# A Mamba mixer and a routed FFN in one kernel: contiguous one-hot tables, later transposes, earlier first weights, and up weights split in two pieces

### Which function is being tuned?

```python
def step(state, xs):                       # the scan, 4 batches of 512 steps, state 512 x 16 each
    d_t, B_t, C_t, u_t = xs
    dA = jnp.exp(d_t[..., None] * A)
    state = state * dA + (d_t * u_t)[..., None] * B_t[:, None, :]
    y_t = jnp.einsum('ben,bn->be', state, C_t)
...
x = x + L0_xattn_ref(ctx_1024, layernorm(x), ...)    # y = (scan + D * u) * silu(z)
...
cw = combine_weights(xt, gate_w)           # 2 of 4 groups, then 4 of 16 experts for each token
for e in range(16):
    a = swiglu(xt @ expert_up_w[e].T)      # 512 -> 2 * 352
    out = out + cw[:, e:e + 1] * (a @ expert_down_w[e].T)
out = out + swiglu(xt @ shared_up_w.T) @ shared_down_w.T     # 2048 tokens of 512
```

### What was edited?

The one-hot tables are stored with the 64 slots outside, so that the inversion reads both operands contiguously. TensorE transposes the rows of block n+2 after the up matmuls of n+1 instead of before, and ScalarE copies them at the end of its turn. The copy of the gather's indices moves from GpSimd to the start of VectorE's turn (`point`). The up weights are split in two pieces instead of four. The first expert's weights and rows are loaded in the last batch, into memory that this batch no longer uses; the order of work behind the scan changes with it. At the start and in the scan small loads, the first norm and the tables of ScalarE are reordered.

```diff
 INVERT_AT = 10
 WS = 64.0
+SPLITS = 2
+EXP_LN = "natural_log_exp_and_others"
 IC = [(c * P, min(P, I - c * P)) for c in range(-(-I // P))]
...
+        def part_of(k):
+            return slice(k * (KT // SPLITS), (k + 1) * (KT // SPLITS))
...
             sp.dma_start(inp_w[:], in_projT).then_inc(inp_in, 16)
-            for dst, src in ((xp_w[:], x_projT), (dt_w[:], dt_projT), (taps[:], conv_w),
-                             (cbias[:], conv_b), (dtbias[:], dt_b), (alog[:], A_log), (Dcol[:], D),
-                             (gate_w[:], gateT)):
+            for dst, src in ((taps[:], conv_w), (cbias[:], conv_b), (alog[:], A_log), (Dcol[:], D)):
+                sp.dma_start(dst, src).then_inc(cw_in, 16)
+            for dst, src in ((xp_w[:], x_projT), (dt_w[:], dt_projT), (dtbias[:], dt_b), (gate_w[:], gateT)):
                 sp.dma_start(dst, src).then_inc(w_in, 16)
...
-                wait(sp, up_lo, b.wn * KT - KT)
-                sp.dma_start(up_raw[:, b.s], upT[bass.ds(e, 1)].squeeze(0)).then_inc(up_in[b.s], 16)
+                wait(sp, up_lo, b.wn * SPLITS - SPLITS)
+                sp.dma_start(up_raw[b.s][:], upT[bass.ds(e, 1)].squeeze(0)).then_inc(up_in[b.s], 16)
...
-            scan_over(sp)
+            sp.wait_ge(dA_ready, DS * ET * (NB - 1))
+            sp.wait_ge(dbu_ready, 8 * ET * (NB - 1))
+            sp.wait_ge(sum_done, DS * ET * (NB - 1))
             load_up(blk(0), E)
-            store_x2(NB - 1)
-
+            load_dn(blk(0), E)
             sp.wait_ge(row_stored[0], 16 * LC)
             load_xg(blk(0))
+            scan_over(sp)
+            store_x2(NB - 1)
+
             load_xg(blk(2))
-            load_dn(blk(0), E)
             for c in range(LC):
                 store_row(LC * (NB - 1) + c, c % 2)
             load_up(blk(1), E + 1)
...
             def gather(b):
 
-                if isinstance(b.n, int) and b.n == NSB:
-                    pool.wait_ge(slots_ready, 1)
                 pool.wait_ge(tr_done, b.q - b.bt_prev)
-                pool.tensor_copy(source[:, b.s, 0:b.bt], tok_of[:, bass.ds(b.m - BT * NSB, b.bt)]).then_inc(source_ok, 1)
                 pool.wait_ge(source_ok, b.n - (NSB - 1))
                 pool.sem_inc(gather_turns, 1)
                 for t in range(b.bt):
-                    pool.indirect_dma_start(out=xg[:, b.s, t, :].bitcast(U32), out_offset=None,
+                    pool.indirect_dma_start(out=xg[b.s][:, t, :].bitcast(U32), out_offset=None,
                                             in_=rows_dram[:, :],
                                             in_offset=bass.IndirectOffsetOnAxis(ap=source[:, b.s, t:t + 1], axis=0)
                                             ).then_inc(xg_in[b.s], 16)
...
+            act.preload_act_table_set(EXP_LN)
             act.dma_start(ctxs[:], ctxT[0]).then_inc(ctx_in, 16)
             act.dma_start(xs[:, 0], x[0]).then_inc(x_in, 16)
-            act.wait_ge(w_in, 16 * 8)
+            act.wait_ge(cw_in, 16 * 4)
...
                     if b + 1 < NB:
                         if e == 0 and last(q):
                             silu_u(b + 1)
+                            act.preload_act_table_set(EXP_LN)
...
                         if e == 3 and q == 2:
                             silu_z(b + 1)
+                            act.preload_act_table_set(EXP_LN)
...
@@ -811,11 +822,15 @@
 
             for e in range(ET):
                 conv_in(0, e, 2)
-                if e:
+                if 0 < e < ET - 1:
                     silu_first(e - 1)
+            silu_z(0, range(0, 2))
+            silu_first(ET - 2)
+            silu_z(0, range(2, ET))
             silu_first(ET - 1)
-            silu_z(0)
             copy_xdbl(0)
+            act.preload_act_table_set(EXP_LN)
+            act.wait_ge(w_in, 16 * 4)
             step_in(0, 0, 2)
             step_exp(0, 0, 1)
...
                 split = after is not None and after.new_w
                 if nxt.new_w:
                     hi_dn(nxt)
-                if after is not None and after.turned:
-                    take_xT(after)
                 if split:
                     hi_up(after, 0)
                 for c in range(NC):
                     silu(nxt, c)
-                    if split:
-                        hi_up(after, c + 1)
+                    if split and c == 1:
+                        hi_up(after, 1)
                     hi_a(nxt, c)
+                if after is not None and after.turned:
+                    take_xT(after)
 
 
             scan_over(act)
+            for k in range(SPLITS):
+                hi_up(blk(0), k)
+            take_xT(blk(0))
+            hi_dn(blk(0))
             for c in range(LC):
-                hi_up(blk(0), c)
                 high(NB - 1, c, 2)
                 copy_xnT(NB - 1, c, 2)
 
-            take_xT(blk(0))
             act.wait_ge(shifted, 1)
             act.activation(r_exp[:], r_exp[:], ACT.Exp).then_inc(exp_ready, 1)
-            hi_dn(blk(0))
-            for k in range(KT):
+            for k in range(SPLITS):
                 hi_up(blk(1), k)
             for c in range(NC):
                 silu(blk(0), c)
...
-            for c in range(LC):
-                turn_y(NB - 1, c, 2)
-            for c in range(LC):
-                turn_xn(NB - 1, c, 2)
-                if c:
-                    gate(NB - 1, c - 1, 2)
-            gate(NB - 1, LC - 1, 2)
-
...
             def turn(cur, nxt, after):
+                if nxt:
+                    up(nxt)
                 if after is not None and after.turned:
                     turn_xg(after)
-                if nxt:
-                    up(nxt)
                 down(cur)
 
+            for c in range(LC):
+                turn_y(NB - 1, c, 2)
             scan_over(pe)
             pe.wait_ge(route_const, 2)
             turn_xg(blk(0))
             up(blk(0))
+            for c in range(LC):
+                turn_xn(NB - 1, c, 2)
+                if c:
+                    gate(NB - 1, c - 1, 2)
+            gate(NB - 1, LC - 1, 2)
...
                     pe.wait_ge(split_ready, 1)
                     pe.wait_ge(rank_read, 1)
-                    values = in_tile[:].rearrange("p v a k -> p (v a) k")
+                    values = in_tile[:].rearrange("p k v a -> p k (v a)")
                     for k in range(KTN):
-                        mm = pe.matmul(pr[:, 0:NV * MAXT], in_line[:, :, k], values[:, :, k], start=(k == 0),
+                        mm = pe.matmul(pr[:, 0:NV * MAXT], in_line[:, k, :], values[:, k, :], start=(k == 0),
                                        stop=(k == KTN - 1))
...
+            def point(b):
+
+                dve.wait_ge(tr_done, b.q - b.bt_prev)
+                dve.tensor_copy(source[:, b.s, 0:b.bt], tok_of[:, bass.ds(b.m - BT * NSB, b.bt)]).then_inc(source_ok, 1)
...
             def turn(cur, nxt, after):
+                if after is not None and after.routed:
+                    point(after)
                 if nxt:
                     split = after is not None and after.new_w
                     if nxt.new_w:
@@ -1309,8 +1331,8 @@
                         lo_up(after, 0)
                     for c in range(NC):
                         gate_up(nxt, c)
-                        if split:
-                            lo_up(after, c + 1)
+                        if split and c == 1:
+                            lo_up(after, 1)
                         lo_a(nxt, c)
                 weigh_y(cur)
 
@@ -1318,13 +1340,13 @@
             gated(4 * NB - 1)
...
             for c in range(LC):
                 add_x(NB - 1, c, 2)
+                if c < SPLITS:
+                    lo_up(blk(0), c)
             dve.wait_ge(x2_ready, NT)
             moments(NB - 1)
             norm_scale(2 * NB - 1)
             for c in range(LC):
                 low(NB - 1, c, 2)
-
-                lo_up(blk(0), c)
             keep_logits(NB - 1, yp[1])
 
...
             def route_tiles():
 
-                link(dve.tensor_tensor(in_tile[:, 0], rows3(count_up[:, 0:MAXT], KTN), cols3(tile_of[:], MAXT),
+                link(dve.tensor_tensor(in_tile[:, :, 0], cols3(count_up[:, 0:MAXT], KTN), rows3(tile_of[:], MAXT),
                                        ALU.is_equal))
 
             def route_lines(half):
 
-                lines = slice(half * (P // 2), (half + 1) * (P // 2))
-                dve.tensor_tensor(in_line[:, lines], rows3(count_up[:, lines], KTN), cols3(line_of[:], P // 2),
-                                  ALU.is_equal)
+                some = slice(half * (KTN // 2), (half + 1) * (KTN // 2))
+                dve.tensor_tensor(in_line[:, some], cols3(count_up[:], KTN // 2), rows3(line_of[:, some], P), ALU.is_equal)
 
             def route_token():
-                dve.tensor_tensor(in_tile[:, 1], in_tile[:, 0], cols3(t_kt[:], MAXT), ALU.mult)
+                dve.tensor_tensor(in_tile[:, :, 1], in_tile[:, :, 0], rows3(t_kt[:], MAXT), ALU.mult)
 
             def route_weight(v):
```

(94 more changed lines are left out.)

### Where does the old version spend its time?

One profiled execution on the slowest core, in us unless ns is written; L12 is line 12 of the kernel. 1 busy time (PEld: TensorE's weight loads), 2 busy tenths in 40 slices (PEclk: granted clock), 3 DMA queues, 4 the chain that ended last, 5 costly groups with the idle time before them and its releaser, 6 DMA issues.

```text
span 1428.7 us, 23191 instructions
## 1 busy us (share of the span) xinstructions
PE 1200.1 (84%) x7363; PEld 729.2 (51%) x7363; DVE 1076.9 (75%) x1742; ACT 742.4 (52%) x1213; POOL 700.1 (49%) x431
## 2 busy tenths in 40 slices
PE   5777777777776776599999999999998898898985
PEld 1212222222221232277774478777776777677763
DVE  3789998999999999767871147667767776777773
ACT  5644734474457353352221036666666676666662
POOL 0656664566466856302441046555554544444442
PEclk8789898989798999879997699999999999999998
DMA  3500410142014200333462048888898998889873
GB/s 112 234 17 0 176 75 31 59 169 82 31 45 163 101 30 0 129 127 60 74 182 30 0 75 252 252 258 249 243 264 252 280 268 268 260 272 277 264 248 45
DMA packets 56568, 212.61 MB, mean 149 GB/s; under 512 B 7728, under 2 KB 7856, under 8 KB 45504
## 3 DMA queue, kind: packets, MB, share of 16 engines
q1 hardware_dynamic: 33920, 160.53, 32.8%
q0 software_dynamic: 22304, 49.82, 16.8%
q10 hardware_dynamic: 288, 1.57, 0.3%
HBM read 173.62 MB, written 38.27 MB: 148 GB/s over the span
## 4 chain that ended last, share of the span: by engine, by line
PE 43%; DVE 22%; issue 13%; DMA 12%; ACT 5%; POOL 2%; DVEq 2%; POOLq 0%; ACTq 0%; SPq 0%
PE pu L1054 21%; DVE dA L1198 11%; PE py L1067 8%; DMA out<-yb,dest 7%; PE yp L992 5%; DVE hc L1207 4%; DMA xg<-rows_dram,source 4%; PE pr L1106 3%; DVE u L1153 2%; PE tp L1076 2%; POOL out L659 2%; DVE stat L1135 1%; PE pp L912 1%; DVE yb L1300 1%; ACT dA L773 1%
## 5 line engine op out<-in xcount | busy, mean ns | idle before, releaser
L1054 PE MATMUL pu<-xT,up_hl 128*128 128x256 f16 (+3 forms) x4608 | 460.9, 263 | 1.4 <-ACT xT L859 1.3
L992 PE MATMUL yp<-hc,ident 128*128 128x512 f32 x512 | 315.4, 718 | 151.3 <-DVE hc L1207 151.0
L1054 PEld LDWEIGHTS pu<-xT,up_hl 128*128 128x128 f16 (+1 forms) x4608 | 422.0, 108 | 32.7 <-issue 2.6
L659 POOL DMA_INDIRECT out<-yb,dest x111 | 225.2, 2029 | 419.6 <-DVE yb L1300 348.9
L577 POOL TENSOR_TENSOR dBu<-du,Bb 128x1024 f32<-128x1024 f32 x128 | 300.9, 2352 | 188.4 <-DVE dA L1198 188.1
L1198 DVE TENSOR_TENSOR_SCAN dA<-dA,dBu 128x512 f32<-128x512 f32 x256 | 310.5, 1218 | 38.1 <-ACT dA L773 37.9
L992 PEld LDWEIGHTS yp<-hc,ident 128*128 128x128 f32 x512 | 88.1, 210 | 358.8 <-DVE hc L1207 345.5
L773 ACT ACTIVATE dA<-delta,negA 128x512 f32<-128x512 f32 x256 | 171.1, 686 | 143.0 <-DVE hc L1207 142.5
L1067 PE MATMUL py<-dn_hl,a_hl 128*128 128x512 f16 (+1 forms) x999 | 226.2, 379 | 0.0
L1269 DVE SCALAR_TENSOR_TENSOR up_hl<-up_raw,up_hl 128x704 f16<-128x704 f32 x200 | 177.5, 889 | 61.6 <-ACT up_hl L833 61.2
L1207 DVE TENSOR_TENSOR hc<-dA,Cb 128x512 f32<-128x512 f32 x256 | 170.9, 673 | 0.0
(11 more groups left out here) (175 smaller groups left out, 867.1 us busy)
## 6 DMA issues: line engine op xcount, KB each, us to landing
up_raw<-in_upT SPq DMA_DIRECT2D x50, 1408.0 KB, 6.3
dn_raw<-in_downA SPq DMA_DIRECT2D x50, 512.0 KB, 5.5
Bb<-bc_dram SPq DMA_DIRECT2D x16, 1024.0 KB, 4.7
Cb<-bc_dram SPq DMA_DIRECT2D x16, 1024.0 KB, 4.7
dn_raw<-in_downB SPq DMA_DIRECT2D x50, 192.0 KB, 6.4
out<-xs SPq DMA_DIRECT2D x16, 256.0 KB, 2.0
rows_dram<-row SPq DMA_DIRECT2D x16, 256.0 KB, 2.1
xg<-rows_dram SPq DMA_DIRECT2D x8, 512.0 KB, 4.5
```

The source lines that it names most:

```text
L659: pool.indirect_dma_start(out=out[:, :], out_offset=bass.IndirectOffsetOnAxis(ap=dest[:, b.s, t:t + 1], axis=0), in_=yb[:, b.s, t, :], in_ ...
L992: pe.matmul(yp[n % 2][:], ident[:], hc[:, r, :], start=False, stop=False, skip_group_check=True).then_inc(sum_done, 1)
L1054: mm = pe.matmul(pu[c][0:m, half * TB:half * TB + b.w], up_hl[:, b.s, w, k, half * I + at:half * I + at + m], xT[:, b.x, v * KT + k, 0:b.w ...
```

### How fast was the old version?

| what | value |
|---|---|
| time, median of 3 | 1431.91 us (1427.72 to 1432.3) |
| the profiled execution's own time | 1430.46 us, span 1428.7 us |
| busy: TensorE, VectorE, ScalarE, GpSimd | 84%, 75%, 52%, 49% |
| last product of the scan's output ends | 592.57 us |
| first expert's up weights, issue to landing | 592.65 us, 7.37 us long |
| first up matmuls of the FFN start, second block's | 618.52 us, 629.83 us |
| granted clock of TensorE from 750 to 800 us, from 850 to 1050 us | 0.70, 1.00 |

### What happened to the run time?

Change in run time: +6.6%.

The changed kernel takes 1525.13 us (1521.49 to 1531.79, four runs) against 1432.11 us; the ratio is 1.0659 (95% interval 1.0614 to 1.0705). The profiled execution has a span of 1524.9 us.

What follows compares the result with a forecast made beforehand. TensorE was taken to set the pace after the scan, standing still only for gathered rows in pairs. Losses of 22 + 53 less gains of 48 were given as about +25 us: 1455 us, range 1390 to 1490; slower 0.69.

Steps and rivals of the forecast that it cites:

- the matmuls of the pairs: Pairs of a two-tile and a one-tile block: without waits, about 19.1 us of TensorE matmuls each.
- the start: Scan and first expert: weights already there save perhaps 8 us, fewer function tables and the earlier start some 10.
- the shared blocks: Shared experts' blocks after the scan: TensorE's matmuls run back to back; the sum held no term for them.
- The turns of two-tile blocks: Routed two-tile turns: rows land 9.6 us in, needed after 8; 12.65 us grows by about 1.5, 22 over 15.
- The pairs of a two-tile and a one-tile block: Routed pairs: TensorE waits 5.5 and 0.7 us; 22.19 us becomes 25.3, 3.1 more, 53 over 17 pairs.
- The inversion: 64 matmuls behind the scan, 45.0 us with strided operands: contiguous ones take 11 to 22, 30 us gone.

### Why the direction was right and the size wrong

The forecast was 25 us slower, 1455 us (its terms, 22 + 53 - 48, come to 27); measured were 93 us more, 1525.13. The direction and its cause were right, and three terms of the sum were not: the matmuls of the pairs, the start, and the shared blocks, which had no term.

The main cause, shown: the gathers of the routed blocks start too late. The copy of their indices was moved from GpSimd, which did it as soon as it had issued the additions of an earlier block to the output, to VectorE, where it stands behind the weighting of the block before, and that ends only after TensorE's previous turn. In the traces the first gather of a two-tile block started 6.5 us ahead of the turn that needs its rows (966.82 and 973.30) and now starts 2.0 us into it (956.61 and 954.64): 8.5 us later. The first gather in the timeline of the kernel before:

```profile
966.82 1.17 POOL L646 DMA_INDIRECT xg<-rows_dram,source  x1 [0.84 <-POOL source L642]
```

With that copy alone put back on GpSimd, the kernel took 1431.41 us instead of 1525.13, and TensorE's 114 us of waits for gathered rows went to none; 39.7 us of waits for ScalarE's copy of the rows came in their place, where there had been 9.0. That the gathers would start late and TensorE wait for them is what was forecast.

- **The turns of two-tile blocks: 22 us forecast, 25.4 measured.** The step was that the rows land 9.6 us into a turn and are needed after 8; TensorE had them 9.57 us into it (954.64 to 964.21). That the later transposes give the gather more time is true and did not suffice: the gather starts 8.5 us later and the rows are needed 8 us later, and from the first gather to the transposes 7.6 us now pass, where 6.5 had been enough. Where the one-tile block's up matmuls come first, only 4.2 us are given. With the transposes put back early and the copy left on VectorE, the kernel took 1913.46 us.
- **The pairs of a two-tile and a one-tile block: 3.1 us each forecast, 5.6 measured; this step failed.** The forecast pair was 19.1 us of matmuls and 6.2 us of waiting. The waiting was sized well: TensorE was idle for 6.1 us a pair (100.8 us over 16.5 pairs). The matmuls were not: they took 21.6 us a pair (356.0 us), and 20.1 already in the kernel before (332.4 us), so the 19.1 were priced too near to full clock. In one pair the granted clock is 0.50 in the transposes behind the wait of 4.67 us; these last 1.68 us, and the down matmuls 5.54 us, where they take 0.90 and 3.89 us in a two-tile turn at a granted clock of 1.00. That is 2.4 us in this pair, an estimate of 40 us if all 16.5 are like it, and about what the sum lacks in the pairs (53 forecast, 91.8 measured). The Trainium skill ("TensorE: Matmul & The Clock Gate", HAM oscillation — how this bites in real kernels) tells of a kernel in which each wait for a transfer throttles the array, so that the next piece of work starts slowly, over and over; the trace agrees, with 0.88 as the mean granted clock over the pairs against 0.97 before. In the other turn of the pair the forecast had 0.7 us of waiting for gathered rows; 0.9 us were measured in that pair, but for ScalarE's copy of the rows.
- **The inversion (64 matmuls on one-hot tables): 30 us forecast to go, 33.1 measured.** With the contiguous tables alone on the kernel before the time was 1395.4 us, 36 us less than before.
- **The start (first weights loaded early, fewer function tables): 18 us forecast to go, 2.5 us more measured; this term failed too.** The scan's last batch did run some 4.6 us earlier (the same four matmuls in the chain at 557.07 us instead of 561.65), and the first expert's up matmuls began at 602.73 us instead of 618.52, but the second block's began at 632.2 instead of 629.7. The queue of loads is why, as its timeline shows:

```profile
606.29 14.22 SPq L469 DMA_DIRECT2D rows_dram<-row  x4
620.56 0.44 SPq L498 DMA_DIRECT2D up_raw<-in_upT  x1
```

The second expert's up weights stand behind the four stores of rows, and those rows are now made later: ScalarE, which makes them, waits 7.4 us for transposes that TensorE now does only behind the first expert's up matmuls (612.22 us). The load was issued at 613.06 us in the kernel before. The prediction had said that the second expert comes late, and counted 8 us all the same.
- **The shared blocks, from the second block's up matmuls to the twelfth's: put at nothing in the sum, +11.0 us.** With the transposes put back early the stretch is 6 us shorter (127.8 against 133.8), with the contiguous tables alone it is 2.7 us longer than before; the rest was not taken apart. Four of VectorE's masks that fill the tables, of 5,056 elements each, went from 2.78 to 5.42 us. The Trainium skill ("VectorE: DVE Perf Modes", What auto-detection actually checks) gives the packed mode of two 16-bit values only to instructions whose tensors all step by one; in the new order one operand is held still along the innermost axis, and the factor of two agrees. (Its rows are now of 79 elements, an odd number, too; but the other mask, in which one operand stood still along rows of an even number in both kernels, took 4.41 us for 4,096 elements in both, the same 1.1 ns an element.)

The pieces of the up weights pointed the other way than one might think: with four pieces again the changed kernel took 1558.27 us. So, with the copy and the transposes as the change has them, two pieces are no cause of the loss. That does not hold for every order of work: with both the index copy and the transposes put back, the kernel still took 1517.69 us, 122 us more than with the tables alone, and which of the parts that remain costs this was not tried.

And the gain that might have been left: with the copy back on GpSimd the 36 us of the tables are still not seen (1431.41 against 1395.4 us with the tables alone). 29 of them are lost in the pairs (388.5 us against 359.1). There TensorE is idle for 42.8 us, nearly all of it waiting for ScalarE's copy of the transposed rows, which the change put at the end of ScalarE's turn; with the tables alone it is idle for 31.5 us there, for gathered rows. The other 18 us are its matmuls, 345.7 us against 327.7, at a mean granted clock of 0.94 against 0.98. 8 more are lost in the shared blocks.

### What carries over to other kernels?

Before an index copy, a flag or any small producer is moved to a faster engine, ask what stands ahead of it in that engine's order and when that ends: 0.16 us on VectorE behind a wait is dearer than 1.4 us on GpSimd a turn ahead. A wait on TensorE is to be priced with the slow matmuls behind it, here 4.7 us of waiting and 2.4 us of lower clock in one pair. A change of several parts is worth trying in parts: one of them alone made this kernel 2.4% faster.

### What was not expected of the hardware?

- With the index copy on GpSimd and the transposes at the start of the turn (1517.69 us), a pair of gathers landed within 3.9 us of the second one's start where that came 1.96 us ahead of a load of 1,408 KB, and in 8.2 us where the load was issued while the second gather was still being issued. The other two-tile turns of this trace agree: the seven second gathers that started 1.96 to 2.95 us ahead of the load landed in 3.8 to 4.6 us, the three that started 1.70 us ahead in 8.1 to 8.9. No run moved the load alone, so that the two share the transfer engines is argued.
- Of these 4.3 us, 1.4 are the issue on GpSimd itself (2.40 us against 0.99). In this trace all 24 gathers whose issue began while VectorE was making a low part of the weights took 1.39 us or more to issue and ended about 0.9 us behind that instruction; the other 55 took 1.28 us or less. No run moved that instruction alone.
- TensorE matmuls of 395 bf16 columns followed each other every 0.70 us with a step of 128 bytes between the columns (and between those of the weights), and every 0.17 us (10.87 us for 64) when they lie side by side. The clock is not why: in the two windows of the kernel before (from:to, length, then busy us and instructions of PE, PEld, DVE, ACT and POOL, granted clock, DMA share, GB/s) the matmuls ran at a granted clock of 1.00 for the first 5.92 us and of 0.50 for the rest, and started 0.70 us apart in both. Which of the two operands sets it was not tried.

```profile
764.28:770.20 5.92, 5.92 (x10) 1.62 (x9) 0.75 (x1) 0.00 (x0) 2.88 (x2) 1.00 0.70 88
770.20:809.10 38.90, 38.90 (x57) 9.83 (x56) 0.00 (x0) 0.00 (x0) 0.00 (x0) 0.50 0.00 0
```

- With the index copy left on VectorE but put one step ahead of the weighting, the kernel took 1455.75 us: all of the loss came back in the turns of two-tile blocks, half of it in the pairs, where VectorE itself comes to the end of its turn no sooner than TensorE and the copy was only 0.8 us earlier.
